# One decoder layer in fp32 on one core: preparation per batch with heads side by side, z in the prefix's bank, one x^T load, split remainders, explicit order

**Profiler page.** How to read it: one execution, slowest core, us unless ns; L and a number is a source line. 1 busy time by engine, 2 the same in 40 slices (tenths; PEclk the granted TensorE clock), 3 DMA queues, 4 the chain that set the end, 5 groups by cost and what they waited for, 6 DMA issues and landing times.

```text
span 195.4 us, 3863 instructions
## 1 busy us (share of the span) xinstructions
PE 180.4 (92%) x1188; PEld 159.6 (82%) x1188; DVE 141.2 (72%) x482; ACT 125.3 (64%) x500; POOL 114.1 (58%) x203
## 2 busy tenths in 40 slices
PE   6899989886989999999999999999999999999691
PEld 6797778774869889989899899889898888987580
DVE  2865763965896798599679977986898586575642
ACT  2238336966875897589559947975897479354240
POOL 3629868588859657774786588558657424130101
PEclk9999999999799999999999999999999999999999
DMA  4996000000000000000000000000000000000000
GB/s 116 337 412 265 3 15 0 2 18 1 0 0 17 0 2 0 18 0 0 3 27 0 2 18 27 0 0 5 13 2 3 15 0 0 3 13 0 0 13 13
DMA packets 3787, 6.67 MB, mean 34 GB/s; under 512 B 555, under 2 KB 2552, under 8 KB 3768
## 3 DMA queue, kind: packets, MB, share of 16 engines
q1 hardware_dynamic: 3624, 6.42, 9.5%
q10 hardware_dynamic: 144, 0.02, 0.1%
HBM read 5.91 MB, written 0.52 MB: 33 GB/s over the span
## 4 chain that ended last, share of the span: by engine, by line
PE 79%; DVE 8%; ACT 4%; DMA 4%; issue 2%; POOL 1%; SPq 1%; POOLq 0%; DVEq 0%
PE c L688 23%; PE b L688 18%; PE y L688 14%; PE c L884 6%; PE aS L688 5%; PE b L829 5%; PE aM L688 5%; DMA wv_sb<-in_wv 4%; ACT probs L584 2%; PE b L848 1%; DVE hid L1172 1%; DVE o_in L1076 1%; SPq L310 1%; ACT hT L621 1%; ACT th L613 1%
## 5 line engine op out<-in xcount | busy, mean ns | idle before, releaser
L584 ACT ACTIVATE probs<-b,top 128x77 f32<-128x77 f32 x128 | 40.2, 350 | 0.8 <-DVE top L1114 0.8
L445 POOL TENSOR_TENSOR probs<-probs,rden 128x462 f32<-128x462 f32 (+1 forms) x24 | 21.0, 875 | 24.1 <-DVE rden L1120 24.1
L688 PE MATMUL y<-wdown_sb,hT 128*128 128x128 f32 x224 | 32.9, 278 | 0.0
L621 ACT COPY hT<-c 128x384 f32<-128x384 f32 (+1 forms) x40 | 18.7, 467 | 21.1 <-PE c L884 21.1
L688 PEld LDWEIGHTS y<-wdown_sb,hT 128*128 128x128 f32 x224 | 29.8, 191 | 1.5
L584 ACT ACTIVATION_READ_ACCUMULATOR probs<-b,top 128x1 f32 x128 | 29.5, 232 | 0.0
L688 PE MATMUL c<-wup_high,x2T_high 128*128 128x384 f32 x72 | 28.2, 392 | 1.2 <-ACT hT L621 1.0
L613 ACT ACTIVATE th<-c 128x192 f32<-128x192 f32 x72 | 25.2, 352 | 6.4 <-PE c L688 5.7
L1164 DVE SCALAR_TENSOR_TENSOR act_g<-th,c 128x192 f32<-128x192 f32 x72 | 23.4, 341 | 6.5 <-ACT th L613 6.4
L688 PE MATMUL c<-wup_low,x2T_high 128*128 128x384 f32 x72 | 24.5, 340 | 0.0
L688 PE MATMUL c<-wup_high,x2T_low 128*128 128x384 f32 x72 | 24.4, 339 | 0.0
(11 more groups left out here) (171 smaller groups left out, 406.1 us busy)
## 6 DMA issues: line engine op xcount, KB each, us to landing
wup_sb<-in_wup SPq DMA_DIRECT2D x3, 576.0 KB, 10.0
wdown_sb<-in_wdown SPq DMA_DIRECT2D x1, 896.0 KB, 12.6
q_sb<-in_q SPq DMA_DIRECT2D x1, 581.0 KB, 6.1
wo_sb<-in_wo SPq DMA_DIRECT2D x1, 512.0 KB, 7.6
x_sb<-in_x SPq DMA_DIRECT2D x1, 512.0 KB, 8.4
out<-out_sb SPq DMA_DIRECT2D x8, 64.0 KB, 1.6
xTt<-in_xT SPq DMA_DIRECT2D x7, 64.0 KB, 2.5
k_sb<-in_k SPq DMA_DIRECT2D x1, 384.8 KB, 4.9
```

The source lines that it names most:

```text
L445: pool.tensor_tensor(w, w, rden[:, h0:h1].unsqueeze(2).to_broadcast([P, h1 - h0, S]), ALU.mult).then_inc(p_ready, 1)
L584: last = act.activation(probs[:, h * S:(h + 1) * S], (b0, b1, b0)[g][:, (h - h0) * S:(h - h0 + 1) * S], ACT.Exp, bias=top[:, h:h + 1], acc ...
L621: act.copy(hT[:, p, 0:w], c[2 * p % 3][:, 0:w]).then_inc(hT_ready, 1)
L688: return pe.matmul(ps, lhsT, rhs, start=start, stop=stop)
```

**Timings so far.**

| | before |
|---|---|
| device time, median of 3 runs | 203.74 us (197.83 to 206.76) |
| the profiled execution's own time | 197.11 us |
| its span | 195.4 us |
| PE, weight load, DVE, ACT, POOL busy | 180.4, 159.6, 141.2, 125.3, 114.1 us |
| mean granted TensorE clock | 0.99 |
| PE's share of the chain that ended last | 79% |

**Task.**

```python
x = layernorm(x + attn(x))        # causal linear attention, 16 heads of 8, x: (2, 512, 128)
x = layernorm(x + xattn(x, ctx))  # cross attention, 16 heads of 64, ctx: (2, 77, 96)
x = layernorm(x + ffn(x))         # 8 experts, top 2, and a shared one, hidden 192
# attn: kv = einsum('bhnd,bhne->bhnde', relu(k)+eps, v); S = cumsum(kv, axis=2)
#       out = einsum('bhnd,bhnde->bhne', relu(q)+eps, S) / (scale * pos); out @ proj_w.T
# xattn: q = LN(x) @ Wq; k, v = LN(ctx) @ Wk, LN(ctx) @ Wv
#        softmax(q k^T / 8) v, heads joined, @ Wo
# ffn: for each expert e: out += comb[:, e] * ((silu(x @ wg[e].T) * (x @ wu[e].T)) @ w_down[e].T)
```

**Modification.**

- The preparation's products of K, G, V, VW and their transposes are done for batch 0 and then for batch 1, each with 77 columns, in 19 fills of a bank per batch instead of 23 groups for both. An even head (partitions 0 to 63) and an odd head (64 to 127) are issued one after the other, into two banks. The filler product ahead of each group of heads is gone.
- q, k and v of a tile come from one product of 384 columns in aM; z is turned in aS, the prefix's bank, and no longer in b0.
- x^T of tiles 1 to 7 is one load in place of seven.
- The remainders of w_up are made by POOL (odd experts) and DVE (even experts) in place of POOL alone.
- The constants have semaphores of their own. A memset ahead of each bn_aggr is gone.
- Each engine's list of pieces is written out for all eight tiles, with an order of its own for each tile.

```diff
-        xTt = sb("xTt", [D, P])
+        xT_sb = sb("xT_sb", [D, TILES, P])
...
-        three = [(n, min(n + 3, H)) for n in range(0, H, 3)]
...
-        alike = [list(range(odd, H, 2))[n:n + 3] for odd in range(2) for n in range(0, H // 2, 3)]
-        four = [(n, n + 4) for n in range(0, B * HKC, 4)]
-        G0 = len(three)
-        VW0 = G0 + len(alike)
-        T0 = VW0 + len(alike)
-        PREP = T0 + len(four)
...
+        K0, K1, G0, V0, V1, G1, G2, W0, W1, W2, T0, T1, T2, FILLS = 0, 1, 2, 4, 5, 6, 8, 10, 12, 14, 16, 17, 18, 19
+        KV, HEADED, TURNED = (K0, K1, V0, V1), (G0, G1, G2, W0, W1, W2), (T0, T1, T2)
+        G_FILLS = (G0, G0 + 1, G1, G1 + 1, G2, G2 + 1)
+
+        def by_act(f):
+            return f % FILLS in G_FILLS or f % FILLS in (K0, V0, W0, W1, W2, T0, T2)
+
+        def by_dve(f):
+            return f % FILLS in G_FILLS or not by_act(f)
+
...
+            load(xT_sb[:, 1:, :], xT[:, 1:, :], xT_loaded)
...
-            def reload(t):
-                if t > 1:
-                    sp.wait_ge(qkv_done, t)
-                sp.dma_start(xTt[:, :], xT[bass.ds(t, 1), :, :].rearrange("a d p -> (a d) p")).then_inc(xT_loaded, 16)
...
+        DVE_REST = (0, 2, 4, 6, 8)
+
+        def low_ready(eng, e):
+
+            mine = e in DVE_REST
+            eng.wait_ge(low_by_dve if mine else low_by_pool, sum((n in DVE_REST) == mine for n in range(e + 1)))
...
             def keep_v(t):
-                act.wait_ge(qkv_done, nth(t))
-                act.copy(v[:, :], aS[:, 0:D]).then_inc(v_ready, 1)
+                act.wait_ge(phi_ready, nth(t))
+                act.copy(v[:, :], aM[:, 2 * D:3 * D]).then_inc(v_ready, 1)
...
                 wait_before(act, xn_low_ready, t)
-                act.activation(xnT[:, :], b0[:, 0:P], ACT.Identity, bias=gx_sb[:, 1:2], scale=gx_sb[:, 0:1])
+                act.activation(xnT[:, :], aS[:, 0:P], ACT.Identity, bias=gx_sb[:, 1:2], scale=gx_sb[:, 0:1])
...
-            def prepare(g):
-
-                ps = prep_banks[g % len(prep_banks)]
-                if g == 0:
+            def prepare(n, pos):
+
+                f = n * FILLS + pos
+                if f == 0:
                     pe.wait_ge(cnT_ready, 1)
-                if g >= len(prep_banks):
-                    prepared(pe, [g - len(prep_banks)])
-                if g < G0:
-                    n, m = three[g]
-                    if n == 0:
-                        pe.wait_ge(ld["k"], 16)
-                    if m > H // 2:
-                        pe.wait_ge(ld["wv"], 16)
-                    for k in range(n, m):
-                        w = wk_sb if k < H // 2 else wv_sb
-                        col = k % (H // 2) * P
-                        last = mm(ps[:, (k - n) * B * S:(k - n + 1) * B * S], w[:, col:col + P], cnT[:, :])
-                elif g < T0:
-                    keep_clock(FILL)
-                    first = g < VW0
-                    if g == G0:
-                        pe.wait_ge(ld["q"], 16)
-                        prepared(pe, [n for n in range(G0) if three[n][0] < H // 2])
-                    if g == VW0:
-                        pe.wait_ge(ld["wo"], 16)
-                        prepared(pe, range(G0))
-                    for n, h in enumerate(alike[(g - G0) % len(alike)]):
-                        rows = slice(h % 2 * DH, h % 2 * DH + DH)
-                        w = wq_sb if first else wo_sb
-                        last = mm(ps[:, n * B * S:(n + 1) * B * S], w[rows, h // 2, :],
-                                  kvT[rows, h // 2 + (0 if first else H // 2), :])
+                fills = [f, f + 1] if pos in HEADED else [f]
+                prepared(pe, [m - len(prep_banks) for m in fills if m >= len(prep_banks)])
+                if n == 0 and pos in (K0, G0, V0, W0):
+                    pe.wait_ge({K0: ld["k"], G0: ld["q"], V0: ld["wv"], W0: ld["wo"]}[pos], 16)
+                if pos in KV:
+                    w = wk_sb if pos in (K0, K1) else wv_sb
+                    for j in range(4):
+                        col = (KV.index(pos) * 4 + j) % (H // 2) * P
+                        last = mm(prep_bank(f)[:, j * S:(j + 1) * S], w[:, col:col + P], cnT[:, n * S:(n + 1) * S])
+                    last.then_inc(prep_mm, 1)
+                elif pos in HEADED:
+                    scores_side = pos in G_FILLS
+                    needed = {G0: [K0], G1: [K0, K1], G2: [K1], W0: [V0], W1: [V0, V1], W2: [V1]}[pos]
+                    prepared(pe, [n * FILLS + m for m in needed])
+                    even, odd = prep_heads(f), prep_heads(f + 1)
+                    for m, pair in enumerate(zip(even, odd)):
+                        for fill, h in zip(fills, pair):
+                            rows = slice(h % 2 * DH, h % 2 * DH + DH)
+                            w = wq_sb if scores_side else wo_sb
+                            last = mm(prep_bank(fill)[:, m * S:(m + 1) * S], w[rows, h // 2, :],
+                                      kvT[rows, h // 2 + (0 if scores_side else H // 2), n * S:(n + 1) * S])
+                            if m == len(even) - 1:
+                                last.then_inc(prep_mm, 1)
                 else:
-                    if g == T0:
-                        prepared(pe, range(VW0, T0))
-                        pe.wait_ge(pool_const, 3)
-                    n, m = four[g - T0]
-                    for k in range(n, m):
-                        j = k % HKC
-                        last = pe.transpose(ps[:, (k - n) * P:(k - n + 1) * P],
-                                            VWT[:, k // HKC, j * P:(j + 1) * P], ident[:, :])
-                last.then_inc(prep_mm, 1)
+                    if pos == T2:
+                        pe.wait_ge(fills_made, 1)
+                    prepared(pe, [n * FILLS + m for m in {T0: (W0, W0 + 1, W1, W1 + 1), T1: (W1, W1 + 1, W2, W2 + 1),
+                                                          T2: (W2, W2 + 1)}[pos]])
+                    j0, j1 = [(0, 4), (4, 8), (8, HKC)][TURNED.index(pos)]
+                    for j in range(j0, j1):
+                        last = pe.transpose(prep_bank(f)[:, (j - j0) * P:(j - j0 + 1) * P], VWT[:, n, j * P:(j + 1) * P],
+                                            ident[:, :])
+                    last.then_inc(prep_mm, 1)
...
             def qkv(t):
                 if is_first(t):
                     pe.wait_ge(ld["first"], 16)
-                wait_before(pe, xT_loaded, t, 16)
+                if t == 1:
+                    pe.wait_ge(xT_loaded, 16)
                 wait_before(pe, r1_ready, t)
-                xT_ = x0T if is_first(t) else xTt[:, :]
-                mm(aM[:, 0:2 * D], xT_, wqkv_sb[:, 0:2 * D])
-                mm(aS[:, 0:D], xT_, wqkv_sb[:, 2 * D:]).then_inc(qkv_done, 1)
+                xT_ = x0T if is_first(t) else xT_sb[:, t, :]
+                mm(aM[:, 0:3 * D], xT_, wqkv_sb).then_inc(qkv_done, 1)
             def turn_q(t):
-                pe.wait_ge(phi_ready, nth(t))
+                pe.wait_ge(v_ready, nth(t))
                 pe.transpose(aM[:, 0:P], phi[:, 0:D], ident[:, :])
-                pe.wait_ge(v_ready, nth(t))
                 mm(aM[:, P:2 * P], phi[:, D:], v[:, :]).then_inc(qT_done, 1)
             def earlier_tiles(t):
                 if is_first(t):
-                    pe.wait_ge(pool_const, 3)
+                    pe.wait_ge(state_made, 1)
                 pe.wait_ge(qT_ready, nth(t))
                 wait_before(pe, state_ready, t)
-                mm(aM[:, 2 * P:3 * P], qTs[:, 0:P], state[:, :]).then_inc(inter_done, 1)
+                mm(aM[:, 3 * P:4 * P], qTs[:, 0:P], state[:, :]).then_inc(inter_done, 1)
             def prefix(t, j):
                 if is_first(t) and j == 0:
                     pe.wait_ge(causal_ready, 1)
+                if j == 0:
+                    wait_before(pe, xn_high_ready, t)
                 pe.wait_ge(kv_low_ready, nth(t, j, 2))
...
             def turn_z(t):
                 pe.wait_ge(z_ready, nth(t))
-                wait_before(pe, r2_ready, t)
-                pe.transpose(b0[:, 0:P], z[:, :], ident[:, :]).then_inc(zT_done, 1)
+                pe.transpose(aS[:, 0:P], z[:, :], ident[:, :]).then_inc(zT_done, 1)
             def scores(t, g):
                 h0, h1 = HEADS[g]
+                if t % PER_B == 0:
+                    first = t // PER_B * FILLS + (G0, G1, G2)[g]
+                    prepared(pe, [first, first + 1])
                 if g == 0:
-                    if is_first(t):
-                        prepared(pe, split)
+                    wait_before(pe, r2_ready, t)
...
             def attend(t, last_part):
-                if is_first(t) and not last_part:
-                    prepared(pe, range(T0, PREP))
+                if t % PER_B == 0:
+                    prepared(pe, [t // PER_B * FILLS + (T2 if last_part else T1)])
+                    if not last_part:
+                        prepared(pe, [t // PER_B * FILLS + T0])
```

(149 more changed lines are left out.)

372 lines of the change are left out of this document (139 added, 233 removed).

**Estimate beforehand.** PE was taken to set the pace. Savings of 2.7, 4.4 and 3 us, less 1 us, were put at 9 us of 197.1 (4.6%); applied to the 203.74 us median this gave 194 us, range 186 to 202.

**Effect.** Change in run time: +4.0%.

| | before | after |
|---|---|---|
| undisturbed executions | 197.11, 197.83 us | 204.89 to 205.59 us, median of four 205.11 |
| ratio, 95% interval | | 1.0401 (1.0359 to 1.0443): slower |
| the profiled execution, its span | 197.11, 195.4 us | 205.59, 203.8 us |
| PE, DVE, ACT, POOL busy | 180.4, 141.2, 125.3, 114.1 us | 184.7, 153.2, 127.6, 110.0 us |
| mean granted clock | 0.990 | 0.952 |

The kernel before also has executions at 200 to 209 us (two of the four here, 203.74 and 206.76 us; most of those whose clock is on record were granted 0.92 to 0.97), and the ratio is taken without them.

A forecast was written before the change was run, and what follows sets the result against it.

The forecast's parts named there:

- the one on the opening: Preparation, first 60 us: the place where time can be won, from fewer fillers, overlapping heads and filled PE gaps.
- gaps of PE from 40 to 60 us: PE idles 2.2 and 1.3 us in two slices; batch 1's preparation fills them and scores start sooner: 3 us back.
- the added work of ACT and DVE: Fifteen more, smaller evacuations on engines held not full, and z sharing a bank with the prefix: minus 1 us.
- the slower case: No overlap of halves, clock falling without fillers, steady-part waits about 1 us per tile: 208 us; chance 0.10 of over 2% slower.
- Fillers: Ahead of the head products: twelve filler products removed from PE, saving about 2.7 us.
- Heads side by side: Head products in pairs on two row halves, about 0.19 us a pair: 6.1 us instead of 10.5, 4.4 us saved.
- The steady part: PE busy 19.99 of 20 us from 100 to 120 us; same work per tile, no gain unless the order opens waits.
- At the end: End of the kernel: PE idles 6.7 of 16 us, left as it is.

**Why the prediction was wrong.**

The prediction was 194 us (186 to 202), the kernel takes 205.1 us. The step that failed is the one on the opening. The forecast said that the gain lay in the preparation, gave 3 us back for gaps of PE from 40 to 60 us, and charged 1 us for the added work of ACT and DVE because these "are not full there"; but the rows of the engines' load that it went by began at 40 us. It had no term for PE running dry from 10 to 20 us behind a full DVE (8.76 of 10 us busy, where it was 6.12), nor for the clock that this costs. A falling clock stood only in the slower case, laid to the missing fillers. The 194 us were also taken from a mixed median of 203.74 us: against the undisturbed 197.1 us the forecast of 9 us less means 188 us, and the kernel takes 8 us more.

**The main cause is TensorE's clock, which falls to half for 17 us because PE is starved in the opening.** From 10 to 20 us PE is busy 5.67 of 10 us, and the granted clock then reads 0.85, 0.50 and 0.79 in three slices of 10 us. With 29 filler products in four places where PE waits between 7 and 24 us, and nothing else changed, the clock is down in no slice before the end, the span falls from 203.8 to 197.7 us and the time from 205.11 to 199.46 us. That is 5.7 of the 8.0 us between 205.1 and the 197.1 us of the profiled execution before. The filled waits still last; what came back, 6.1 us of span for 8.6 us of clock, is what the clock had cost. The Trainium skill, "TensorE: Matmul & The Clock Gate", Part 1, calls the throttled clock the default that activity releases; this case's trace agrees, with 0.50 after the idle stretch and 1.00 when fillers cover it.

**Where the starvation comes from.** The new order brings PE to the first prefix product of tile 0 at 13.01 us, where it was 17.00, and phi and POOL's large products move forward with it (POOL's first from 13.33 to 8.80 us). DVE's list does not follow: the 15 chained operations of the decay's logarithm moved from ahead of phi to behind it, and so under POOL's products, where seven of them take 3.47 us in place of 1.55. DVE's first product with the prefix starts at 17.16 us, hardly earlier than before (17.84 us), and the copy that frees a bank for the preparation comes after it. So PE waits 4.2 us and no preparation product is ready to fill them, where in the kernel before it had head products meanwhile.

How much of the loss is this one wait is less clear. With the logarithm ahead of phi the seven operations take 1.55 us again, but PE still idles 3.9 us from 10 to 20 us, the clock is still at half for 17.1 us, and the time stays at 205.4 us. That run opened a wait of its own, 2.4 us for a DVE operation behind the decay's scaling, which it had moved there; the rest were 1.1 us for POOL's remainders, 0.9 us for DVE's product with the prefix and 0.5 us for a mask from POOL. With only the 4.2 us wait filled the clock was at half for 6.8 us and the span 200.6 us in the fastest of four executions, and their median 204.5 us; with all four waits filled the span was 197.7 us. So it is the early waits together that cost the clock. The longest comes from the order of DVE's list; a better order was not run. On the stretched operations the Trainium skill, "SBUF — State Buffer", "SBUF: two separate sides", says that DVE and GpSimd share one pair of ports, which an instruction holds exclusively. The 3.47 against 1.55 us agree with it.

**Fillers: 2.7 us of PE removed, forecast as gain.** The kernel before with only its fillers left out has a span of 195.5 us against 195.4 us. That is no clean price: this execution also lost 3.4 us of clock in the opening (the kernel before 1.8 us, later), behind a load that landed late, ahead of any place where one of the twelve fillers had stood. From 20 to 60 us 1.4 us of the 2.7 came back as idle time of PE. So the gain that was forecast did not show, and how much of it the late load hid stays open. Nor did fillers hold the clock in the kernel after: six put back ahead of the pairs of head groups left it at 0.93 and 0.94, and 208.0 us or more.

**Heads side by side: forecast 4.4 us.** The products that read kvT take 9.37 us of PE at full clock (measured with the early waits filled) where they took 11.56 us: 2.2 us. The halves do overlap, two products starting within 0.01 us of each other:

```profile
11.01 0.27 PE L666 MATMUL c<-kvT,q_sb 64*128 64x77 f32 x1
11.02 0.27 PE L666 MATMUL y<-kvT,q_sb 64*128 64x77 f32 x1
11.12 0.27 PE L666 MATMUL c<-kvT,q_sb 64*128 64x77 f32 x1
```

Issued one half after the other they take 11.32 us, and the kernel 1.9 us of span more. The term was mis-sized at two places. A pair takes 0.22 us in the middle of a group (two steps of 0.11 us), not 0.19, so the 32 pairs take 7.2 us. The other 2.2 us are the starts and ends of the twelve groups, where the first step takes 0.17 us and the last product runs out for 0.27: a group of three pairs takes 0.90 us, of which six steps of 0.11 are 0.67. The estimate had no term for these.

**A term left out.** The products of K and V were also cut into two batches, 32 of 77 columns for 16 of 154, and have no partner to overlap with. They take 8.04 us at full clock where they took 4.89 us. These are the rows of the products that read cnT up to 60 us, first before, then with all early waits filled:

```profile
0.00:60.00 60.00, 4.89 (x32) 0.97 0.27 95
```
```profile
0.00:60.00 60.00, 8.04 (x64) 1.00 0.31 100
```

An instruction of 77 columns takes about 0.12 us (16 in 1.91 us), one of 154 columns 0.15 to 0.16: half the columns do not halve it. The Trainium skill, "TensorE: Matmul & The Clock Gate", "LDWEIGHTS (loading the stationary operand)", gives a weight load as columns / 1.2 in ns, whatever the rows; for 128 columns that is an estimate of 107 ns, and the 0.12 us are near it. With +3.2 us here and -2.2 us on the heads the preparation costs PE 1 us more than before.

**The steady part: forecast unchanged.** From 60 to 180 us PE idles 4.3 us where it idled 1.3 us, and DVE is busy 98.2 us where it was busy 95.1 us. PE's idle time grew by 3 us in all, less than the 1 us per tile of the forecast's slower case. First before, then after:

```profile
60.00:180.00 120.00, 118.68 (x825) 107.42 (x825) 95.10 (x342) 85.79 (x364) 71.46 (x125) 1.00 0.02 7
```
```profile
60.00:180.00 120.00, 115.72 (x793) 103.66 (x793) 98.23 (x313) 86.61 (x365) 70.50 (x118) 1.00 0.01 4
```

The waits that are listed there in the kernel after are all for DVE; before, most were for ACT (1.0 of 1.2 us):

```profile
PE c L865 <- DVE hid L1139: 2.0, 5, 1.0
PE b L829 <- DVE x L1100: 1.3, 3, 0.8
PE aS L765 <- DVE o L1053: 0.9, 2, 0.5
```

**What was right.** The gaps from 40 to 60 us closed, from 3.5 to 1.3 us of idle PE, 2.2 us less, and the clock there is 1.00 where it was 0.90 and 0.92, another 1.8 us; the 3 us forecast are there, and the opening lost more. (At the end PE idled 6.1 of 15.4 us before, and not 6.7 of 16: the slice ran beyond the span. The sum did not use it.) What stays open is the split of the last 2.3 us of span, 197.7 against 195.4 us. The filled waits, the preparation's 1 us and the steady part's idle time point the same way; none of them was undone alone at full clock.

**What to carry to other kernels.**

Ahead of a new order, ask of the first 30 us whether PE is fed there, and price a starved stretch by what the clock takes afterwards, not by its idle time: 4.3 us of idle time from 10 to 20 us were followed by 17 us at half clock. When PE's list is moved forward, move what it waits for on the other engines with it. A filler product in a wait can show what the clock is worth: 29 of them made this kernel 5.7 us faster, while six between ready products, with the wait left open, left the clock down. Before cutting a product's columns, check that it has a partner to run beside, as one with weights of its own does not get cheaper in proportion (0.12 us at 77 columns against about 0.16 at 154).

**What the runs showed that was not expected.**

Some small DVE operations became five to six times longer under POOL's large ones: of the chained 128x32 operations that take 0.19 us, four took 0.97, 0.98, 1.15 and 1.15 us, one for each of POOL's four large products (1.06 to 1.32 us), and each ended within 0.1 us of that product. The operations between them kept their 0.19 us. The kernel with its early waits filled varied by 0.2 us in four executions (199.37 to 199.55), at a clock of 0.999 to 1.00; with only the longest wait filled the four ran from 202.3 to 206.2 us at 0.975 to 0.957. And the timing of one load moved the clock: in the kernel before without fillers the load of k landed 6.1 us after its issue in place of 4.9, PE waited 1.9 us for what hung on it, and the clock read 0.50 from 10 to 15 us where it had read 1.00. That execution still ended level (195.5 against 195.4 us of span); why it caught up was not taken apart.
